# Key norms of unit 0 and the first weight-decode operations take other places around the barrier behind the preamble

## The edit

On VectorE `kred(0)` goes from the end of `start()` to the beginning of `loop()`, ahead of `tables()`. The first calls of `lm` move back in the list: `lm(0, 0)` no longer stands ahead of `mk(0, 0)` but behind `mk(0, 1)`, and the next three follow one by one. On GpSimd `nk(0)` goes from `start()`, where it stood ahead of the six DMA issues, to `loop()` behind `la(0, 3)`, and `la(1, 0)` goes from ahead of `sub(0, 0)` to behind `sub(0, 30)`. No operation is added or taken away.

```diff
@@ main_dve, end of start()
             v.tensor_copy(pc[:, 2, :], p.rc).then_inc(s["pieces"], 1)
-        kred(0)
@@
     def loop():
+        kred(0)
         tables()
-        lm(0, 0)
         mk(0, 0)
-        lm(0, 1)
         x(0, 0)
         att(0, 0)
         mk(0, 1)
+        lm(0, 0)
         x(0, 1)
         att(0, 1)
-        lm(0, 2)
         mk(0, 2)
+        lm(0, 1)
         x(0, 2)
         att(0, 2)
-        lm(0, 3)
         cvk(0, 2, 1)
         mk(0, 3)
+        lm(0, 2)
         cvk(0, 2, 2)
         x(0, 3)
         cvk(0, 2, 3)
         att(0, 3)
+        lm(0, 3)
+        cvk(0, 3, 1)
         lm(1, 0)
-        cvk(0, 3, 1)
         cvk(0, 3, 2)
@@ main_pool, start()
         gp.memset(m.N1[1][:], 0.0)
-        nk(0)
         for k, d in enumerate((dr.gcd, dr.gad)):
             po.wait_ge(s["pieces"], 5 * k + 5)
             for b in range(1, NB):
                 gp.dma_start(...)
@@ main_pool, loop(), behind tables(), ixf(0) and la(0, 0) to la(0, 3)
         ixf(1)
-        la(1, 0)
+        nk(0)
         sub(0, 0)
...
         sub(0, 30)
+        la(1, 0)
         la(1, 1)
         la(1, 2)
```

## What the kernel has to compute

```python
x = layernorm(X)                                   # (4, 1024, 256)
mixed = silu(causal_conv4(x @ W_qkv.T))            # 16 q heads, 16 k heads, 32 v heads, all 128 wide
q, k = l2norm(q), l2norm(k)                        # the key norms are what the change moves
beta = sigmoid(x @ W_b.T); g = -exp(A_log) * softplus(x @ W_a.T + dt_bias)
decay = exp(tril(gc_i - gc_j))                     # gc: sums of g within a chunk
A = -(k_beta @ k.T * decay) * strict; Tm = inv(eye - A)
for each chunk:                                    # state S, 128 x 128 for each v head
    v_new = Tm @ v_beta - (Tm @ (k_beta * exp(gc))) @ S
    out = (q * exp(gc)) @ S + (q @ k.T * decay) @ v_new
    S = S * exp(g_last) + (k * exp(g_last - gc)).T @ v_new
y = X + layernorm((rmsnorm(out) * silu(x @ W_z.T)) @ W_out.T)
w = lut[idx]                                       # decoding of the feed-forward weights
y = y + layernorm((silu(y1 @ Wg.T) * (y1 @ Wu.T)) @ Wd.T)     # y1 = layernorm(y)
```

## Baseline

| what | value |
|---|---|
| time, median of 3 runs | 4693.45 us (4693.4 to 4694.74) |
| the profiled execution's own time | 4695.35 us |
| its span | 4693.2 us |
| PE matmul busy | 4520.2 us (96%) |
| DVE busy | 3785.7 us (81%) |
| ACT busy | 2890.7 us (62%) |
| POOL busy | 2698.7 us (58%) |

### Profiler output for the unedited kernel

One profiled execution on the slowest core, in us unless ns is written; L12 is line 12 of the kernel. 1 busy time (PEld: TensorE's weight loads), 2 busy tenths in 40 slices (PEclk: granted clock), 3 DMA queues, 4 the chain that ended last, 5 costly groups with the idle time before them and its releaser, 6 DMA issues. The chain is left out here.

```text
span 4693.2 us, 98481 instructions
## 1 busy us (share of the span) xinstructions
PE 4520.2 (96%) x33236; PEld 3328.1 (71%) x33236; DVE 3785.7 (81%) x8453; ACT 2890.7 (62%) x5548; POOL 2698.7 (58%) x8592
## 2 busy tenths in 40 slices
PE   4899999999999999999999999999999999998798
PEld 2577777777777777777777777777777777776444
DVE  6688888888888888888888888888888888885554
ACT  3466666666666666666666666666666666664111
POOL 1566666666666666666666666666666666664000
PEclk7899999999999999999999999999999999999899
DMA  3212212122121221212222122121221112110200
GB/s 104 43 38 47 49 37 46 38 47 49 37 57 36 49 47 37 48 45 49 47 48 45 39 47 49 37 52 42 47 57 38 43 41 50 43 38 22 69 14 18
DMA packets 575856, 210.05 MB, mean 45 GB/s; under 512 B 455181, under 2 KB 539661, under 8 KB 574329
## 3 DMA queue, kind: packets, MB, share of 16 engines
q1 hardware_dynamic: 574392, 200.48, 18.6%
q0 software_dynamic: 960, 3.28, 0.3%
HBM read 155.84 MB, written 47.81 MB: 43 GB/s over the span
## 5 line engine op out<-in xcount | busy, mean ns | idle before, releaser
L711 DVE SCALAR_TENSOR_TENSOR CV<-pp,CW,CV 128x1023 f32<-128x1023 f32 (+2 forms) x768 | 979.8, 1276 | 33.0 <-ACT CV L1114 22.8
L332 PE MATMUL pp<-A,W 128*128 128x512 f32 x2048 | 962.7, 598 | 9.3 <-DVE CV L711 8.6
L1423 POOL TENSOR_TENSOR TM<-UL,XL 128x126 f32<-128x126 f32 (+22 forms) x1984 | 700.9, 353 | 252.3 <-DMA UL<-c_u 121.7
L1426 POOL TENSOR_TENSOR UL<-UL,TM 128x126 f32<-128x126 f32 (+22 forms) x1984 | 734.2, 370 | 155.4
L332 PEld LDWEIGHTS pp<-A,W 128*128 128x128 f32 x2048 | 373.9, 193 | 305.7 <-issue 294.6
L1202 ACT ACTIVATE QE<-qa,TAB 128x128 f32<-128x128 f32 x1024 | 319.1, 363 | 415.2 <-PE qa L455 413.7
L871 DVE SCALAR_TENSOR_TENSOR CO<-CO,ty,SZ 128x128 f32<-128x128 f32 x1024 | 341.5, 395 | 223.6 <-ACT SZ L1231 216.5
L497 PE MATMUL emit<-Wz,A 128*128 128x256 f32 x2048 | 497.3, 386 | 1.0 <-DVE A L885 1.0
L518 PE MATMUL emit<-Wo,NTr 128*128 128x256 f32 x2048 | 494.2, 384 | 0.8 <-ACT NTr L1247 0.8
L1213 ACT ACTIVATE VS<-qa,EB 128x128 f32<-128x128 f32 x1024 | 319.8, 365 | 224.1 <-PE qa L465 221.8
L834 DVE SCALAR_TENSOR_TENSOR St<-St,TAB,kv 128x128 f32<-128x128 f32 x1024 | 309.9, 344 | 162.0 <-PE kv L474 156.2
(11 more groups left out here) (227 smaller groups left out, 9925.6 us busy)
## 6 DMA issues: line engine op xcount, KB each, us to landing
W<-wqkv SPq DMA_DIRECT2D x256, 128.0 KB, 2.6
XL<-xb SPq DMA_DIRECT2D x128, 256.0 KB, 4.0
xb<-X SPq DMA_DIRECT2D x512, 32.0 KB, 1.6
UL<-c_u SPq DMA_DIRECT2D x64, 256.0 KB, 4.2
ub<-UL SPq DMA_DIRECT2D x128, 128.0 KB, 3.1
Wo<-wo SPq DMA_DIRECT2D x64, 256.0 KB, 3.2
N<-ub SPq DMA_DIRECT2D x256, 64.0 KB, 2.2
Wz<-wz SPq DMA_DIRECT2D x64, 256.0 KB, 4.3
```

The source lines that it names most:

```text
L332: ins = t.matmul(bk.pp[:, 512 * h:512 * h + 512], m.W[:, c, k, :], m.xnT[:, w // KH % 2, c, 512 * h:512 * h + 512], start=c == 0, stop=c == 1)
L711: v.scalar_tensor_tensor(m.CV[:, t, d:S], bk.pp[:, 0:S - d], m.CW[:, w % KH, t, 3 - d:4 - d], m.CV[:, t, d:S], ALU.mult, ALU.add).then_inc ...
L1423: gp.tensor_tensor(m.TM[:, 0:a, 0:b], m.UL[:, 0:a, k:k + 1].to_broadcast([128, a, b]), m.XL[:, k, k + 1:32].unsqueeze(1).to_broadcast([128 ...
L1426: gp.tensor_tensor(m.UL[:, 0:a, k + 1:32], m.UL[:, 0:a, k + 1:32], m.TM[:, 0:a, 0:b], ALU.subtract).then_inc(s["sub"], 1)
```

## On the chip

Change in run time: -0.29%.

| | before | changed |
|---|---|---|
| median of 8 runs each | 4694.54 us (4692.95 to 4695.44) | 4680.78 us (4678.98 to 4682.33) |
| span of the profiled execution | 4693.2 us | 4679.5 us |
| PE matmul busy | 4520.2 us | 4520.8 us |
| DVE busy | 3785.7 us | 3784.1 us |

The ratio is 0.9971 with a 95% interval of 0.9961 to 0.9982: 13.8 us or 0.29% faster. No engine has less work; all of it is a shift that is complete within the first 101 us.

A forecast was written before the change was run, and what follows sets the result against it. It took every later unit to wait behind the barrier and the first decay tile, with PE busy 96% from there. Gains of 5.1 + 5.9 + 0.3 = 11.3 us gave 4682.2 us, range 4677.5 to 4687.5.

The forecast's parts named there:

- The barrier: Between preamble and main loop: without nk(0) ahead of GpSimd's stores, SyncE comes last and it opens about 5.1 us earlier (4 to 6).
- The first decay tile: Behind the tables on VectorE: mk goes first instead of waiting behind lm(0, 0) for the index cast, 5.9 us earlier.
- the first tap of the third convolution: On VectorE: one lm less ahead of the convolution gives 0.3 us.
- Moved work hidden: In the main loop: kred(0), some 3 us, fits VectorE's wait for transposes, nk(0) GpSimd's wait for its first substitution data.
- about 1 us of slack: At lm(1, 1), which must now wait for la(1, 0) behind the substitution: about 1 us to spare, so no cost.
- The way to the other side: Prologue matmuls at a lower granted clock and la(1, 0) holding VectorE at lm(1, 1) eat the shift: 4697 us; slower had 0.03.

## Looking back

### Why the prediction was right, with one term too small

**The main cause.** The change removes two idle stretches that every later unit stood behind, and the whole shift reaches the end. About 7.5 us come from the barrier that all engines pass between preamble and main loop. Each engine runs a drain before it reports there. In the preamble GpSimd had its last six stores to issue but first waited for the key sums and ran a Newton chain on them, so that its last issue ended at 79.5 us and its drain at 83.1; now the issues end at 71.4 and the drain at 75.5. About 5.9 us come from behind the tables: VectorE stood 5.67 us at the first decode operation, waiting for an index cast that GpSimd had queued behind four table stores, and now does the first decay tile in that time. Another 0.3 us come from one decode operation less ahead of the first tap of the third convolution. Both parts together made the kernel 13.8 us faster (4694.54 to 4680.78 us). With only the key sums and the Newton chain moved the kernel gained 6.9 us, with only the decode operations moved 7.6 us, each with an interval of some 4 us either way. The traces are sharper: the first decay tile starts 7.58 us earlier by the barrier, 0.11 of it by a shorter preamble, and 5.87 us by the decode operations' new place.

**The barrier: right engine, wrong size.** The prediction named GpSimd as the last to come in the kernel before, and put its last issue at 71.3 without the chain (measured 71.36). It put SyncE's last issue about 1 us later than before (measured 0.8, 74.17 against 73.34). It then took the 3.9 us between GpSimd's last issue and the opening for a cost of the barrier itself, charged it to whichever engine came last, and made SyncE that engine: a gain of 5.1 us, 4 to 6. That step failed. The 3.9 us belong to GpSimd's drain behind its own stores, which ran at the same time as SyncE's last loads. With SyncE's loads taken out of the preamble the opening stayed where it was, 6.28 us behind VectorE's last piece of the decay rows; with the chain put behind the stores, the drain took 0.82 us instead of 4.73. The same 3.9 us put behind GpSimd's own last issue would have given 71.3 + 3.9 = 75.2, a gain of 8.1 us; the opening was measured at 75.76, 4.4 us behind that issue, a gain of 7.6 us. The term was 2.5 us too small and the total by as much: 11.3 forecast, 13.8 measured.

**The first decay tile: right.** The prediction read 5.9 us from the end of the tables to the first tile and put the cause on the wait for the cast. Measured 5.87, counted from the opening of the barrier. The cause is shown by a kernel in which only GpSimd's cast went ahead of its table stores: the old order on VectorE stayed, the first tile started 5.85 us earlier and the kernel was 6.2 us faster, nearly all that the reordering of the decode operations brings (6.0 us at the tile, 7.6 us in time). The 0.35 us of such an operation matters once, ahead of the first tap of the third convolution: 0.3 forecast, 0.26 measured (that tap starts 13.71 us earlier, the tile 13.45).

**Moved work hidden: right.** The prediction put the key sums into VectorE's wait for the transposes and the Newton chain into GpSimd's wait for its first substitution data. The key sums ended at 78.70, and VectorE then still waited 2.70 us for the transposes. The Newton chain ran from 108.23 to 111.82 on GpSimd, and the first substitution step waited another 1.88 us for its data. The addition `la(1, 0)`, now behind the substitution, cost nothing either: the prediction saw about 1 us of slack ahead of `lm(1, 1)`, which waits for it, and it was 3.2 us (141.57 to 144.81). The substitution itself began 15.6 us earlier (113.70 against 129.28).

**The way to the other side didn't happen.** The fear was that the prologue's matmuls meet a lower granted clock and that the first units run out of step. The first eight projection matmuls behind the barrier took 6.60 us against 6.59 before, at a granted clock of 0.55 of full speed in both, and the states of units 0 and 1 were both cleared 13.7 us earlier.

### What to carry to other kernels

Ask of each engine in a preamble what it still owes when it reaches the barrier, and look at the drains on the barrier's own line before a stretch ahead of the opening is called the barrier's cost. Here 4.7 to 4.8 us of it belonged to GpSimd alone, whose last work was issuing stores; SyncE came through in 0.4 us with a store under way. So let GpSimd issue its stores first and compute behind them: with just that exchange the barrier opened 6.5 us earlier. Where an engine stands at the head of a pipeline for a by-product (here decoded weights that the last stage needs 4 ms later), look for what its producer queued in front of it: moving the consumer started the first tile 6.0 us earlier, moving the producer 5.85 us.

### What the hardware showed that was not expected

GpSimd's drain took 4.69 to 4.84 us in each of the runs in which its last work was DMA issues, and 0.82 us where 3.6 us of small operations came between. The rows of its last two stores, first in the kernel before, then in the changed one (last line: issue to landing, us min/median/max):

```profile
L1494 POOL DMA_DIRECT2D gad<-V x2: 636/652/669, 78.3 to 78.8; - x2
...
DMA to landing us min/median/max: 3.8/3.9/4.0
```

```profile
L1493 POOL DMA_DIRECT2D gad<-V x2: 552/568/585, 70.3 to 70.8; - x2
...
DMA to landing us min/median/max: 4.2/4.3/4.4
```

The last store has landed by 82.8 before (78.8 + 4.0) and by 75.2 in the changed kernel (70.8 + 4.4), and the drains end at 83.1 and 75.5, 0.3 us behind both. That fits a drain that waits for the landing. The drain's own length differs by only 0.1 us between the two, so a fixed cost behind late DMA issues isn't excluded by these runs. Work of VectorE was not what it waited for: with three of the six stores given to SyncE, GpSimd's drain ran from 66.3 to 71.0, while VectorE worked until 69.8, and was as long. SyncE's drain took 0.2 to 0.4 us, once with a store still under way.

The busy row of a GpSimd DMA ends long before the data has landed: in the kernel before the last one is issued at 78.8, its row ends at 79.5 and its landing is at up to 82.8. The Trainium skill says the same in "Perfetto Trace Analysis", section "DMA Instruction — SWDGE (GPSIMD)": the end that the profiler reports is the end of the generation of descriptors and not of the data's movement. The trace agrees. The Trainium skill's "DMA: Bandwidth & Descriptors", section "Anatomy of one DMA — SWDGE (gpsimd) path", has 2.0 us plus the bytes at 436 GB/s for one such DMA, which makes an estimate of 2.5 us for 192 KB; in the kernel before the first of the six took 2.8 us and the last three, queued behind others, 3.8 us in the median, and the measurement decides.

The same first matmuls of the prologue took more or less time from kernel to kernel. Timeline of PE in the kernel before and, below, in the one with only the cast moved, in which they come 5.9 us earlier:

```profile
120.20 6.59 PE L332 MATMUL pp<-A,W 128*128 128x512 f32 x8 [2.25 <-DVE CV L711]
132.04 5.80 PE L332 MATMUL pp<-A,W 128*128 128x512 f32 x8 [4.81 <-DVE CV L711]
```

```profile
114.33 5.97 PE L332 MATMUL pp<-A,W 128*128 128x512 f32 x8 [2.25 <-DVE CV L711]
125.56 5.37 PE L332 MATMUL pp<-A,W 128*128 128x512 f32 x8 [4.81 <-DVE CV L711]
```

The eight matmuls are the same, and 0.6 and 0.4 us shorter in the second kernel. The mean granted clock over these rows is 0.55 and 0.63 of full speed in the first and 0.61 and 0.68 in the second, so TensorE spent a smaller part of them at 1.2 GHz and a larger at 2.4. In both kernels the four matmuls of the first tile ahead of them (99.55 and 93.70) ran at 0.50, the lower level. That adds about 1 us to that kernel's shift: 5.9 us at its first tile, 7.1 where the state of unit 0 is cleared (174.12 against 181.18). With the Newton chain behind the stores the same two rows took 5.80 and 5.37 us, and a shift of 7.0 us at the first tile became 8.5 at the state. With SyncE's loads moved behind the barrier the first tile's own matmuls took 1.13 us at a granted clock of 0.95, against 2.07 us at 0.50 in the changed kernel, and the state was cleared 2.1 us earlier (165.42 against 167.49), though the barrier had opened only 0.6 us earlier. What sets the moment at which the clock rises is not shown by these runs. So a shift in this prologue can end up 1 us or more off the moments that were moved, and a single run says little about a gain of that size.
